# Queue, multiply, bias and split positions of the item groups moved in a streamed graph-aggregation kernel

## The diff under test

Four lists of positions change; no instruction is added or taken away. In `LOAD_BEFORE` the item load of groups 5 and 6 goes into the queue before pieces 16 and 17 instead of 18 and 19, that of groups 9 and 10 before pieces 36 and 37 instead of 34 and 35. In `H_BEFORE` groups 1, 7, 8 and 11 are multiplied one or two pieces earlier. In `BIAS_AFTER` the bias of groups 2, 4 to 10 and 12 is added one to four pieces later. In `H_AFTER` group 6 is split one piece later and group 11 two.

```diff
-LOAD_BEFORE = [0, 6, 18, 26, 34, 42]
-H_BEFORE = [0, 3, 8, 10, 15, 22, 24, 30, 32, 38, 41, 46, 49]
-BIAS_AFTER = [None, 4, 9, 13, 17, 24, 25, 31, 34, 38, 44, 50, 56]
-H_AFTER = [None, 5, 12, 14, 19, 27, 31, 37, 43, 49, 55, 61, 67]
+LOAD_BEFORE = [0, 6, 17, 26, 36, 42]
+H_BEFORE = [0, 2, 8, 10, 15, 22, 24, 29, 30, 38, 41, 44, 49]
+BIAS_AFTER = [None, 4, 10, 13, 18, 25, 28, 33, 38, 41, 45, 50, 59]
+H_AFTER = [None, 5, 12, 14, 19, 27, 32, 37, 43, 49, 55, 63, 67]
```

## What the kernel has to compute

```python
h = item_feat @ W_item.T + b_item            # (10000, 128)
b = user_feat @ W_user.T + b_user            # user_feat = relu(layernorm(x))
out = x + relu(adj @ h + b)                  # adj is (10000, 10000), float32
```

## Where the time went without the edit

| what | before |
|---|---|
| median of 3 runs | 181.57 us (181.47 to 181.94) |
| profiled execution, its own time | 181.68 us |
| span of its slowest core | 179.7 us (all cores 178.1 to 179.7) |
| TensorE busy | 167.9 us (93%) |
| VectorE busy | 144.2 us (80%) |
| ScalarE busy | 110.7 us (62%) |
| DMA queue of the loads | 94.4% of 16 engines' span, 56.59 MB |
| ScalarE idle before L379, awaiting DMA | 48.9 us |

### Profiler output for the unedited kernel

How to read it: one execution, slowest core, us unless ns; L and a number is a source line. 1 busy time by engine, 2 the same in 40 slices (tenths; PEclk the granted TensorE clock), 3 DMA queues, 4 the chain that set the end, 5 groups by cost and what they waited for, 6 DMA issues and landing times.

```text
span 179.7 us, 2422 instructions; the slowest of 8 cores (178.1 to 179.7 us)
## 1 busy us (share of the span) xinstructions
PE 167.9 (93%) x898; PEld 141.3 (79%) x898; DVE 144.2 (80%) x152; ACT 110.7 (62%) x107; POOL 0.7 (0%) x6
## 2 busy tenths in 40 slices
PE   6929589999999999999999999999999999999993
PEld 4718468788888888888986887878888888788882
DVE  3179399789998978678957984978899888999691
ACT  3061574979586573659357736578586595977550
POOL 1000000000000000000000000000000000000000
PEclk9999999999999999999999999999999999999999
DMA  6999999999999999999999999999999999999922
GB/s 178 241 323 310 321 332 364 321 344 340 343 337 320 343 362 328 345 341 356 326 316 325 340 335 333 343 342 343 345 331 336 363 300 341 336 325 325 299 90 84
DMA packets 9162, 56.73 MB, mean 316 GB/s; under 512 B 1040, under 2 KB 1584, under 8 KB 5056
## 3 DMA queue, kind: packets, MB, share of 16 engines
q1 hardware_dynamic: 9152, 56.59, 94.4%
HBM read 55.95 MB, written 0.64 MB: 315 GB/s over the span
## 4 chain that ended last, share of the span: by engine, by line
DMA 40%; PE 40%; DVE 10%; issue 4%; ACT 3%; SPq 2%; DVEq 0%
DMA a_ring<-adj_blocks 40%; PE sums L538 36%; DVE low_ring L442 6%; ACT high_ring L379 3%; PE h_ps L531 2%; DVE xr L503 1%; PE sums L616 1%; DVE h_low L434 1%; DVE h_sum L427 1%; PE h_ps L571 0%; SPq L346 0%; SPq L352 0%; SPq L351 0%; SPq L353 0%; SPq L338 0%
## 5 line engine op out<-in xcount | busy, mean ns | idle before, releaser
L442 DVE TENSOR_TENSOR low_ring<-a_ring,high_ring 128x1250 fp32r<-128x1250 f32 (+3 forms) x83 | 111.4, 1378 | 20.7 <-ACT high_ring L379 20.4
L379 ACT ACTIVATE high_ring<-a_ring 128x1250 fp32r<-128x1250 f32 (+3 forms) x83 | 94.6, 1180 | 49.2 <-DMA a_ring<-adj_blocks 48.9
L538 PE MATMUL sums<-high_ring,h_high 128*128 128x512 f32 (+1 forms) x234 | 61.0, 366 | 5.6 <-ACT high_ring L379 5.6
L538 PE MATMUL sums<-low_ring,h_high 128*128 128x512 f32 (+1 forms) x234 | 59.4, 360 | 1.2 <-DVE low_ring L442 1.1
L538 PE MATMUL sums<-high_ring,h_low 128*128 128x512 f32 (+1 forms) x234 | 59.2, 358 | 0.0
L538 PEld LDWEIGHTS sums<-high_ring,h_high 128*128 128x128 f32 x234 | 39.3, 193 | 12.8 <-issue 6.6
L538 PEld LDWEIGHTS sums<-low_ring,h_high 128*128 128x128 f32 x234 | 38.7, 191 | 10.1 <-DVE low_ring L442 3.4
L538 PEld LDWEIGHTS sums<-high_ring,h_low 128*128 128x128 f32 x234 | 39.1, 192 | 7.0
L372 ACT ACTIVATE h_high<-h_sum 128x768 fp32r<-128x768 f32 x13 | 10.8, 833 | 12.6 <-DVE h_sum L427 12.6
L531 PE MATMUL h_ps<-first,item_ring 128*128 128x128 f32 x144 | 18.1, 276 | 0.0
L531 PEld LDWEIGHTS h_ps<-first,item_ring 128*128 128x128 f32 x144 | 17.0, 192 | 0.5
(11 more groups left out here) (36 smaller groups left out, 21.0 us busy)
## 6 DMA issues: line engine op xcount, KB each, us to landing
a_ring<-adj_blocks SPq DMA_DIRECT2D x21, 1280.0 KB, 18.3
a_ring<-adj_blocks SPq DMA_DIRECT2D x12, 512.0 KB, 8.4
a_ring<-adj_blocks SPq DMA_DIRECT2D x5, 1228.0 KB, 18.4
a_ring<-adj_blocks SPq DMA_DIRECT2D x5, 1152.0 KB, 18.7
item_ring<-item_groups SPq DMA_DIRECT2D x6, 768.0 KB, 14.3
a_ring<-adj_blocks SPq DMA_DIRECT2D x2, 640.0 KB, 9.5
a_ring<-adj_blocks SPq DMA_DIRECT2D x1, 1190.0 KB, 10.0
a_ring<-adj_blocks SPq DMA_DIRECT2D x3, 339.0 KB, 7.2
```

The source lines that it names most:

```text
L379: nc.scalar.activation(ring(high_ring, HIGH_UNITS, i), raw(i), ACT.Copy).then_inc(high_done, 1)
L442: nc.vector.tensor_tensor(ring(low_ring, LOW_UNITS, i), raw(i), ring(high_ring, HIGH_UNITS, i).bitcast(F32), ALU.subtract).then_inc(low_do ...
L538: return nc.tensor.matmul(sums[b][:, 0:WIDTHS[b]], weights[:, at:at + HID], moving[:, lo:hi], start=start, stop=stop)
```

## On the chip

Run time went up by 0.73%.

| what | before | changed |
|---|---|---|
| median | 181.64 us (181.47 to 181.94, 4 runs) | 183.11 us (182.97 to 183.59, 4 runs) |
| span of the slowest core of the profiled execution | 179.7 us | 181.6 us |
| spans of the eight cores | 178.1 to 179.7 us | 178.3 to 181.6 us |
| TensorE busy on the slowest core | 167.9 us | 169.7 us |

The ratio is 1.0073, with a 95% interval of 1.0044 to 1.0102. The measured 183.11 us lies above the predicted 181.2 us and above its range, which ended at 182.0 us.

The account below looks back on a forecast made before the run. The prediction took TensorE to bound the kernel, the adjacency stream close behind. Of 0.76 us of middle waits about 0.45 us goes, less 0.1 us at the start: 181.57 - 0.35 = 181.2 us, range 180.5 to 182.0.

Parts of the forecast that it names:

- At most 0.2 us lost: Start, group 1 before piece 2: TensorE starts 1.05 us later awaiting the transposed rows' copy; at most 0.2 us lost.
- a later gap of 0.87 us: TensorE's idle time at 26.86 us, awaiting VectorE's low half of piece 3; the late start was to come out of it.
- The hold of the queue: Item load before pieces 16 and 17 holds them until group 2's release, pieces come late mid-kernel: 182.3 us; slower 0.18.
- About 0.45 us of waits in the middle: Of 0.76 us of TensorE waits mid-kernel, about 0.45 us goes, as moved bias and group 11 multiplication cover pieces 42 to 45.
- The item load that waits for group 8: Released by group 8's earlier multiplication; piece load behind it issued some 3 us earlier, but hardly landing earlier with DMA full.

## Review

### Why the prediction was wrong

**The main cause.** The change is slower (0.73%, and 0.44% on a second chip) because two of its entries work together. Group 1 is multiplied one piece earlier, so TensorE stands idle just before it, 2.9 to 4.4 us, for the copy of the transposed rows; then seven of eight cores run at half clock (0.50) for several microseconds. On those seven cores of the profile group 2 is done 0.4 to 2.4 us later than before, judged by the issue of the item load that waits for it. The late start or the half clock by itself does not do this: with group 1 put back five cores still ran at half clock for as long (mean clock 0.79 from 20 to 28 us, as on six of the seven), yet the load was issued by 39.9 us on every core. And the item load that waits for group 2 has moved ahead of pieces 16 and 17, so that the late release finds the DMA engines at the end of what was issued. With the item load put back alone the kernel took 0.9988 of before, with group 1 put back alone 0.9993: either cures it. Put into the kernel before one at a time, they gave 1.0007 and 1.0010, which no interval sets apart from 1. Twelve filler matmuls in the idle time, with both entries left in place, kept the clock at 1.00 and gave 0.9993, 1.27 us less than the change on the same chip. The fill is the cleanest evidence: it changes only what TensorE does while it waits, and the start of the group stays behind the copy.

**"At most 0.2 us lost" at the start: this step failed.** The prediction saw the wait, had TensorE start 1.05 us later than before, let a later gap of 0.87 us take that up, and put 0.1 us of loss into its sum. This account of the waits was sound as long as the matmuls keep their speed: with the fillers, the item load that waits for group 2 was issued at 39.1 to 40.1 us (mean 39.5), where before it was 38.6 to 40.1 us (mean 39.4). The prediction took that speed for granted. In the changed kernel the mean was 40.7 us. On its slowest core the group's twelve matmuls took 2.93 us where they had taken 1.51 us, and three sets of products 1.23 to 1.39 us where 0.74 to 0.82 us is usual, at a granted clock of 0.50; that core was 1.67 us late by 36 us. The warning stood in the profile before: the kernel had already lost its clock there on two cores of eight, and the slowest core, the only one that the prediction read, was not one of them. Those two cores had stood idle for 3.4 us ahead of piece 2, the other six for 1.6 to 2.6 us.
The Trainium skill says of this gate, in "TensorE: Matmul & The Clock Gate", section "Part 1: The HAM clock gate (the 'warmup' mystery)": "the default state is throttled, and activity releases the throttle." The traces agree: 0.50 on seven cores after the idle stretch, 1.00 on all eight from 20 to 28 us once it was filled.

**The hold of the queue, which the sum priced at nothing.** The prediction named the hold of pieces 16 and 17 as its strongest way to slower, at 182.3 us, and gave slower 0.18; the sum has no term for it. The hold was half of what happened. Alone, the position cost nothing that could be seen (1.0007, interval up to 1.0033): released by 40.1 us, the engines kept 335 GB/s or more. Released from 40.7 us on, ten of ten cores fell to 282 to 326 GB/s, and the DMA share of one dropped to 0.47 at 42 us. With pieces 16 and 17 ahead of the held load, six cores released from 40.8 to 41.5 us kept 340 or more. What failed was to treat the start and the queue as two separate items of a sum, though the semaphore of the held load is set by TensorE.
The Trainium skill, in "DMA: Bandwidth & Descriptors", section "Anatomy of one DMA — SWDGE (gpsimd) path", states that a semaphore wait is done by the sequencer that issues, before dispatch, while the engines only drain their queues. The traces agree for this queue: on the slowest core of the changed kernel one waiting item load held all piece loads behind it, and nothing was issued for 13 us.

**About 0.45 us of waits in the middle was to go: it went, but the time did not follow.** In the changed kernel every core is busy 19.97 us or more from 100 to 120 us, against 18.97 to 19.78 before. Part of that is its lateness: a TensorE that comes late waits less. With group 1 put back, and so hardly any lateness, the mean idle time per core there is 0.26 us against 0.63 us before, and 0.10 us of waits for pieces has appeared from 140 to 160 us; the time was 0.9993 of before, with an interval of 0.2% to either side, which neither shows nor excludes a gain of 0.3 us. In the changed kernel itself the waits behind 140 us reach 0.96 us on the slowest core. The item load that waits for group 8, forecast some 3 us earlier, went out 2.3 us earlier on the core that the prediction had read (86.95 us against 89.28 us).

**What stays open.** The late start reaches the end in two ways: through late pieces (the slowest core of the first profile, whose chain runs over DMA up to 145 us), and directly, where no wait is left to absorb it (the slowest core of the profile on the second chip, whose chain lies on TensorE alone from 23.0 us on). With the hold taken away by a third room for item loads and the half clock left, the kernel took 1.0013 (0.9989 to 1.0038), 0.74 us less than the change on the same chip; the intervals are too wide to split the loss between the ways. The fetched bytes do not settle it either: in the single profiles the change on the second chip was 0.5 MB short by 60 us and slower, the kernel with group 1 put back 0.8 MB short and not slower. So it is shown that the two entries cause the loss together, and that the late release thins the fetch; that the thinner fetch is what lengthens the time is not shown. The two entries alone, put into the kernel before, gave 1.0029 against 1.0044 for the whole change, so whether its other entries add anything is not settled either. The changed kernel was not run beside the four kernels that tested single entries; they are judged against the kernel before on their chip.

### What to carry to other kernels

A wait put in front of TensorE can cost, beside its length, the speed of what follows; look at the granted clock around the place on all cores, and if independent work can't be put there, fill it. A load that waits for a semaphore holds everything behind it in its queue: count how much is issued ahead of it and how late its release may come on the worst core before you move it forward. When two moved pieces of a schedule are joined by a semaphore, price them together, as each alone may cost nothing.

### What the runs showed of the hardware

The fetch depended on some 0.6 us in the release of the held load, which the mean load does not show: with the same queue order, release by 40.1 us left 335 to 351 GB/s, release from 40.7 us on 282 to 326 GB/s. Between them both outcomes occur (352 GB/s with release at 40.53 us, 320 GB/s at 40.44 us).

The half clock differs from core to core of one kernel. In the changed kernel the idle stretch ahead of group 1 was 2.92 to 4.43 us on the seven cores whose clock fell and 3.16 us on the one where it did not; before, 3.38 and 3.40 us ahead of piece 2 on the two that fell and 1.61 to 2.60 us on the other six. In kernels with group 1 before piece 3, two, five and five cores of eight had it between 20 and 28 us; with group 1 before piece 2, five to seven of eight. The time of the program is that of its slowest core, so a delay on one core can lengthen it for the whole chip.
